# Both sends of a batch's routed rows issued together by GpSimd, one slot behind ScalarE's copies into the rows

## The diff under test

GpSimd issued the first send in slot 6 and the second in slot 7. Now it issues both in slot 7, one behind the other. ScalarE made its copy into the first row in slot 6 and into the second in slot 7; now it makes both in slot 6. The semaphores and the rest are as before.

```diff
-R_SUM, R_STAT, R_T, R_LOGIT, R_TOP, R_RANK, R_PLACE, R_SEND0, R_SEND1 = 0, 0, 2, 3, 4, 5, 6, 6, 7
+R_SUM, R_STAT, R_T, R_LOGIT, R_TOP, R_RANK, R_PLACE, R_TAIL, R_SEND = 0, 0, 2, 3, 4, 5, 6, 6, 7
...
-            for n in range(NU * (B - 1), NU * (B + 1) + R_SEND1 + 1):
+            for n in range(NU * (B - 1), NU * (B + 1) + R_SEND + 1):
                 slot(n // NU, n % NU)
...
-                if u == R_SEND0 and has(b - 2):
+                if u == R_TAIL and has(b - 2):
                     need_b(act, s.tail_ok, b, -1)
                     nc.scalar.activation(row[:, 0, H:RW], tail[:, 0, :], ACT.Copy).then_inc(s.tail0, 1)
-                if u == R_SEND1 and has(b - 2):
                     nc.scalar.activation(row[:, 1, H:RW], tail[:, 1, :], ACT.Copy).then_inc(s.tail1, 1)
...
-                if u == R_SEND0 and has(b - 2):
+                if u == R_SEND and has(b - 2):
                     need_b(pool, s.tail0, b, -1)
                     need_b(pool, s.pos_ok, b, -1)
                     send(0, s.sent0)
-                if u == R_SEND1 and has(b - 2):
                     need_b(pool, s.tail1, b, -1)
                     send(1, s.sent1)
```

## The computation

```python
x = x + attention(layernorm(x), ctx)          # q, k, v; softmax; projection
xf = layernorm(x)                             # 2048 tokens of 256 channels
probs = softmax(xf @ gate_w.T)                # 8 experts
weights, selected = top_k(probs, 2)
weights = weights / weights.sum(-1)
for e in range(8):
    out += cw[:, e:e+1] * ((silu(xf @ w1[e].T) * (xf @ w3[e].T)) @ w2[e].T)
x = x + out
```

## The kernel as it stood

| | before |
|---|---|
| time, median of 3 runs | 1107.74 us (1107.23 to 1110.09) |
| profiled execution: its time, its span | 1108.25 us, 1106.4 us |
| TensorE busy | 950.9 us (86% of the span) |
| VectorE busy | 903.3 us (82%) |
| ScalarE busy | 838.7 us (76%) |
| GpSimd busy | 537.6 us (49%) |
| GpSimd's waits for ScalarE's copies into the rows, from 300 to 740 us | 17.3 us at the first send (9 times), 20.0 us at the second (9 times) |
| TensorE's waits for `pp` in the same stretch | 21.4 us (18 times) |

### Profiler output for the unedited kernel

How to read it: one execution, slowest core, us unless ns; L and a number is a source line. 1 busy time by engine, 2 the same in 40 slices (tenths; PEclk the granted TensorE clock), 3 DMA queues, 4 the chain that set the end, 5 groups by cost and what they waited for, 6 DMA issues and landing times. The chain is left out here.

```text
span 1106.4 us, 23400 instructions
## 1 busy us (share of the span) xinstructions
PE 950.9 (86%) x6578; PEld 721.3 (65%) x6579; DVE 903.3 (82%) x2330; ACT 838.7 (76%) x2284; POOL 537.6 (49%) x467
## 2 busy tenths in 40 slices
PE   1569999999999999999999999999876269999990
PEld 0347777777777687877778777777755136666660
DVE  6999999999999999999898999999999624444434
ACT  4789998989889898989889898988996224444440
POOL 3565556565656656565555656565553202222230
PEclk9599999999999999999999999999999679999995
DMA  9500300000000000000000000000144211111107
GB/s 353 229 1 2 120 6 11 7 14 2 13 5 10 10 5 13 2 14 5 10 10 5 10 5 14 0 14 5 55 147 157 58 44 58 57 58 59 59 35 233
DMA packets 25577, 52.84 MB, mean 48 GB/s; under 512 B 3408, under 2 KB 19024, under 8 KB 23344
## 3 DMA queue, kind: packets, MB, share of 16 engines
q1 hardware_dynamic: 19696, 40.38, 10.7%
q0 software_dynamic: 3408, 9.34, 2.3%
q10 hardware_dynamic: 2432, 2.63, 0.7%
HBM read 40.90 MB, written 13.42 MB: 49 GB/s over the span
## 5 line engine op out<-in xcount | busy, mean ns | idle before, releaser
L922 POOL TENSOR_TENSOR sfac<-svar,neghalf 128x6 f32<-128x6 f32 x128 | 255.1, 1993 | 164.9 <-DVE svar L753 164.9
L356 PE MATMUL ps_qkv<-w_parts,xq 128*128 128x512 f16 (+1 forms) x1024 | 194.2, 334 | 23.0 <-DVE w_parts L601 20.2
L526 ACT ACTIVATE pp<-ps_s,nmax 128x128 f32<-128x128 f32 x512 | 185.4, 406 | 18.3 <-DVE nmax L736 15.7
L914 POOL TENSOR_TENSOR pp<-pp,rinv 128x512 f32<-128x512 f32 x128 | 134.2, 1048 | 101.7 <-DVE rinv L732 100.9
L356 PEld LDWEIGHTS ps_qkv<-w_parts,xq 128*128 128x128 bf16 x1024 | 101.7, 100 | 80.8 <-issue 28.9
L388 PE MATMUL ps_y<-wp_parts,catq 128*128 128x256 f16 x1024 | 134.4, 275 | 3.4 <-DVE catq L799 3.4
L338 PE MATMUL ps_s<-qkT 128*128 128x128 f32 x1024 | 136.6, 277 | 0.0
L400 PE MATMUL ps_o<-pT,vv 128*128 128x256 f32 x512 | 132.5, 382 | 0.0
L554 ACT ACTIVATE qkT<-ps_qT,lnq 128x512 f32<-128x512 f32 x128 | 103.9, 812 | 34.7 <-PE ps_kT L415 34.7
L538 ACT ACTIVATE work<-ps_qkv 128x768 f32<-128x768 f32 x128 | 110.7, 865 | 21.9 <-DVE work L758 21.9
L375 PE MATMUL ps_pT<-ident,pp 128*128 128x128 f32 x512 | 79.8, 279 | 55.1 <-POOL pp L914 55.1
(11 more groups left out here) (170 smaller groups left out, 2045.4 us busy)
## 6 DMA issues: line engine op xcount, KB each, us to landing
w_raw<-in_wup SPq DMA_DIRECT2D x8, 1024.0 KB, 4.8
w_parts<-in_wunit SPq DMA_DIRECT2D x7, 1024.0 KB, 10.8
t_xg<-rows SPq DMA_DIRECT2D x39, 129.0 KB, 2.0
t_yy<-ybuf SPq DMA_DIRECT2D x16, 256.0 KB, 4.3
wp_parts<-in_wpunit SPq DMA_DIRECT2D x7, 512.0 KB, 16.1
ctx_raw<-in_ctxT SPq DMA_DIRECT2D x16, 128.0 KB, 2.0
wp_raw<-in_wdown SPq DMA_DIRECT2D x4, 512.0 KB, 4.4
w_raw<-in_wdown SPq DMA_DIRECT2D x4, 512.0 KB, 3.7
```

Of the source, the lines that this page charges most:

```text
L356: last = nc.tensor.matmul(dst, xq[:, version, c, :], wt[:, u, c, lo:lo + w], start=(c == 0 and half == 0), stop=(c == KC - 1 and half == 1))
L526: last = nc.scalar.activation(pp[:, k % 2, j, :], ps_s[:, j * P:(j + 1) * P], ACT.Exp, bias=nmax[:, k % 2, j:j + 1], scale=1.0, accum_out= ...
L914: nc.gpsimd.tensor_tensor(pp[:, k % 2, :, :], pp[:, k % 2, :, :], rinv[:, k % 2, :].unsqueeze(2).to_broadcast([P, UH, P]), ALU.mult).then_ ...
L922: nc.gpsimd.tensor_tensor(sfac[:, k % 2, :], svar[:, :], neghalf[:, :], ALU.pow).then_inc(s.fac, 1)
```

## A guess before measuring

In attention TensorE works nearly without a gap, stopping only for `pp` behind sends (0.94 and 1.44 us). Gaining about 1.5 us a batch over fourteen batches, about 21 us, gives 1087 us, range 1078 to 1099 us.

## On the chip

Change in run time: -1.6%.

| | before | after |
|---|---|---|
| time, median of 5 runs each | 1107.44 us (1105.79 to 1110.09) | 1088.86 us (1088.63 to 1090.93) |
| ratio after to before, 95% interval | | 0.9839 (0.9822 to 0.9856) |
| span of the profiled execution | 1106.4 us | 1086.9 us |
| TensorE's waits for `pp`, from 300 to 740 us | 21.4 us, 18 times | 10.5 us, 9 times |
| VectorE busy, whole span | 903.3 us | 888.8 us |

The kernel is 18.6 us faster. The lines of `kernel.py` behind the change have moved up by one: `pp` is now L913, `sfac` L921, the sends L894 and L895, VectorE's clip of `yb` L748 (L749 before).

The account below looks back on a forecast made before the run.

Parts of the forecast that it names:

- Slot 7's stop of 0.94 us goes: TensorE's wait at slot 7's `pp` transpose: with no send ahead, `pp` starts soon after 520 us, transpose at about 522.1.
- `sfac` begins about 0.8 us earlier, and the pair puts slot 0's `pp` at about 527.5 in place of 529.0: GpSimd, slot 7: `sfac` ends near 524.5, then two sends of 1.45 us without waits, then slot 0's `pp`.
- The second stop shrinks to about 0.9 us: TensorE's wait at slot 0's `pp` transpose, 1.44 us before: transpose at about 528.7 instead of 530.18.
- About 1.5 us a batch in fourteen batches, 21 us: Whole gain: fourteen batches send while later units are in the pipeline; the last two batches' sends bring nothing.
- way to the other side: Paired sends beside VectorE's bf16 work take 1.963 instead of 1.058 us; 0.3 us a batch lost, about 1112 us; slower 0.04.
- Landing a slot later does no harm: Rows written by the sends: landing a slot later is harmless, since the row's next writer comes three slots on.

## Review

### Why the prediction was right

The prediction was 1087 us with a range of 1078 to 1099 us, the measured time 1088.86 us, against 1107.44 us before.

**The main cause.** TensorE was held at its transposes by GpSimd's product `pp`, and that came late because a send, with its wait for ScalarE, stood ahead of it in GpSimd's order. In the middle of attention (300 to 740 us) TensorE's waits for `pp` fell from 21.4 to 10.5 us over nine batches, and a batch's period from 49.20 to 47.77 us. Thirteen batches with that gain make 13 x 1.43 = 18.6 us, the measured difference of the medians. That it meets it to a tenth is in part luck: the same product gives 13 x 1.23 = 16.0 us with the sends moved alone and 13 x 0.98 = 12.7 us with ScalarE's copies moved alone, where 14.0 and 11.8 us were measured (1092.86 and 1095.05 us, beside 1106.88 us before in the same rounds). Neither part is the whole cause. The early copies alone take away slot 0's stop of 1.44 us, as the send ahead of it need not wait any more, and leave a new one of 0.47 us in slot 1; the later send alone takes away slot 7's stop of 0.94 us and leaves 1.36 us in slot 0. The single gains do not add up, because with both sends in slot 7 the pair holds up slot 0's `pp` for 1.17 us though it waits for nothing.

**"Slot 7's stop of 0.94 us goes": right.** It is gone with the change and with the sends moved alone, and it stays at 0.94 us with the copies moved alone. From transpose to transpose slot 7 fell from 6.99 to 5.89 us.

**"`sfac` begins about 0.8 us earlier, and the pair puts slot 0's `pp` at about 527.5 in place of 529.0": right, though the first half was given without a reason.** In the kernel before `sfac` had waited 0.31 us for VectorE's variances, so an earlier `pp` alone would not have brought it forward. Counted from slot 6's transpose, `pp` was forecast 11.4 us behind it and came 11.51 us behind it (before: 12.92 us). The 0.8 us that `sfac` gained came through VectorE: its clip of `yb`, ahead of the variances, took 1.10 us beside slot 7's late `pp` and takes 0.28 us now. An estimate from these rows: with a clip of 1.10 us `sfac`, the pair and slot 0's `pp` would each come 0.82 us later, and of the 1.43 us a batch some 0.6 us would be left; no run tried that. The pair took 3.14 us, where twice 1.45 us was counted; the first send, beside VectorE's bf16 work at the end of slot 7, takes 1.18 us instead of 1.06 us, and its `pmark` 0.37 us instead of 0.19 us.

**"The second stop shrinks to about 0.9 us": right in kind, small by a quarter.** It measured 1.17 us. The transpose itself came as forecast, 12.68 us behind slot 6's where 12.6 us were counted; TensorE was only ready a little earlier than that count had it.

**"About 1.5 us a batch in fourteen batches, 21 us": the number of batches was one too many.** A batch gave 1.43 us, and thirteen of them did. In the fourteenth the first send ran beside VectorE's 2.32 us split of the experts' weights and took 2.91 us; TensorE's two stops there sum to 6.89 us, where they had been 6.02 us. Between this batch's slot 6 and the experts' first tile the lead over the kernel before fell from 19.1 to 17.5 us. By the experts' fourth tile it was 18.9 us again; what brought it back is not shown. The prediction's way to the other side was that the paired sends run beside VectorE's bf16 work and take 1.963 us each, and that the gain is lost. Beside the bf16 work the first send took only 1.18 us and the second 0.99 us; a send was stretched that far, and further, by another operation, and only in one batch with attention work behind it.

**"Landing a slot later does no harm": right.** No wait for the landed rows appears among the waits of attention's middle after the change; nor does one with the second send moved two slots further on.

**What the remaining stop is worth.** With the second send moved from slot 7 two slots on, behind slot 1's `pp`, slot 0's stop of 1.17 us vanished, but stops of 0.45 us in slot 1 and 0.51 us behind the moved send took its place, and the time was 1087.21 us and not the 1080 us that the stop's size had promised. In slot 1 GpSimd waits in its order 0.42 us for a statistic of VectorE, which has no idle time in the slot before and takes 6.06 us for it, where TensorE needs 5.51 us when nothing stops it. That this sets slot 1's stop is read from the traces; no run tried it by itself.

### What to carry to other kernels

An engine that is half idle can still set the time, through the order of its program: look at what stands ahead of the one instruction that the busy engine waits for, and put work that waits for others behind it, at a place where its own condition has long been met. A late instruction can cost a second time by running beside an operation of another engine that it slows; count that too. And do not book a stop's whole length as the gain of removing it: the next limit, by the traces VectorE here, half a microsecond behind, sets how much is paid out.

### What the runs showed of the hardware

In attention's middle VectorE's clip of 128x512 in bf16 took 0.28 us as a rule and 1.10, 1.01, 0.93 and 0.74 us where GpSimd's product of 128x512 in fp32 had begun 0.11 to 0.46 us before it; each time it ended 0.15 to 0.16 us behind the product. Beside GpSimd's `sfac` a `tensor_scalar` of that size took 0.28 to 0.29 us. In the middle of attention an indirect DMA took GpSimd 1.06 us in slot 6, 0.99 us as the second of a pair, 1.18 us where bf16 operations of VectorE with two inputs in SBUF ran beside it, and, in the fourteenth batch, 2.91 us when it started 0.34 us behind a 128x2048 operation of VectorE of 2.32 us (with two inputs and an output in SBUF). The Trainium skill, page "SBUF — State Buffer", section "Who interferes with whom", says that a DMA issued by GpSimd is starved while VectorE holds the ports that the two share; the send of 2.91 us agrees, as it ended 0.93 us behind that operation. Whether this operation of VectorE holds the ports in the way the page means, no run here shows.
